# Second layer: the part of older states is added to the first product on VectorE instead of by an identity product on TensorE

## The chip, the cores and the metric

The kernel runs on one core of a Trainium2 chip. The metric is the device time of one launch in microseconds; the number that counts is the median over several runs. A core has TensorE (PE, matrix products into PSUM), VectorE (DVE), ScalarE (ACT), GpSimd (POOL) and SyncE (SP, which issues DMAs). Each engine works through its own instructions in order; they wait for each other through semaphores.

## What is computed

Four layers, each applied to a group-normalised copy of the image and added back to it: an attention over regions, a diffusion layer, a second attention over regions, and a convolution. The batch is 8 images of 56 x 56 pixels with 256 channels, in float32. The change touches the second layer alone:

```
h = h0 = s                                        # s: the normalised input
Dx, Dy, Ax, Ay, Bx, By, E, D, c0, ...             # coefficients per pixel and channel, made once per image
for _ in range(5):
    prev = h
    h = D * (c0 * h0 - 2.0 * E * h + cm_x * roll(h, 1, axis=2) + cp_x * roll(h, -1, axis=2)
             + cm_y * roll(h, 1, axis=3) + cp_y * roll(h, -1, axis=3))
    h = h + D * (2.0 * DT) * s
    h0 = prev
out = relu(bn(h))
```

A step thus has five terms with the present state `h` (itself, two neighbours in x, two neighbours in the channel) and one term made of older things, `D*c0*h0 + D*2*DT*s`, called the rest here.

## The kernel before, in words

Channels lie on the 128 partitions, two per partition, so a chunk of 4 image rows is 2 x 224 = 448 elements on each partition (`A1`). An image has 14 chunks. All five steps of a chunk are done in place while the chunk is on chip. A chunk has a parity `p`; two chunks are in work at once, one at its steps 0, 1, 2 and the one before it at its steps 3 and 4, and the coefficients of the next chunk are made in the same stretch. The order is written out by hand: every engine has a function `turn(r)` that is unrolled for r = -2 to 14, and the engines meet by semaphores only. Turn r is counted here from the first product of step 0 of chunk r (line 1739) to that of the next chunk.

One step of one chunk goes through four engines:

- VectorE (`step`, lines 1730 to 1747) multiplies the five coefficient planes with the state: `prod[p]` is 5 planes of 448. For step 0 the state is read from SBUF in two halves (L1739, 1120 elements each); for steps 1 to 4 it is read from PSUM (L1746, 2240 elements). Its completion counts up `v_made[p]`.
- TensorE (`sums`, lines 814 to 833) waits for `v_made[p]` and adds the planes up in a PSUM bank, with shifts in x done by addressing and shifts in the channel done by shift matrices: plane 0 (L821), planes 1 and 2 shifted (L822, L823), the wrapped edges (L825), the rest from `hcopy` (L827, with a wait for `rest_made1` before it), plane 4 in halves (L830) and plane 3 in halves (L832, L833). Each float32 product appears in the trace as two records (x2). L821, L822, L823, L825, L827 and L830 use the identity. The last counts up `summed[p]`.
- ScalarE (`copy`, L1308) copies the new state to `hcopy` for steps 0 to 2 and counts up `h_evac[p]`, for which the next product of VectorE waits (step 4 waits for `summed` itself).
- GpSimd (`rest`, L1899 and L1901) makes out of the copy of the state of step k-2 the rest for step k, in place in `hcopy`, and counts up `rest_made1[k-1]`. For steps 0 and 1 the rest comes from the input (`source`, L1886 to L1892).

The order of VectorE in a turn is: step 0 of chunk r, Sobel sums of chunk r+2 (L1677 to L1681), step 3 of chunk r-1, the shares of chunk r+1 (L1686 to L1694), its flux (L1701), step 1 of chunk r, the scaled flux (L1707, L1708), step 4 of chunk r-1, the coefficients of chunk r+1 (L1718 to L1727), step 2 of chunk r, one denominator (L1670). The order of TensorE is: flux (L801), sums 0 of chunk r, one convolution batch if the table `CONVS` has one for this turn (L790, 72 records), sums 3 of chunk r-1, sums 1 of chunk r, a second batch if there is one, sums 4 of chunk r-1, the coefficient turn (L811), sums 2 of chunk r. `CONVS` puts two batches in turns 0, 1, 3 and 7 and one in turns 4, 5, 6 and 8; turns 2 and 9 to 13 have none. GpSimd does in a turn: differences of chunk r+2 (L1859 to L1868), flux of r+1 (L1878 to L1880), rest 4 of r-1, rest 2 of r, source of r+1, rest 3 of r, and the join into the residual (L1908). The source of chunk r+1 waits for sums 3 of chunk r-1 before it writes (L1888).

`dve.drain()` makes VectorE finish what it has begun before its next instruction starts; it stands where an instruction reads what the one before it wrote.

Of the kernel before, what the change touches and what calls it, by code (L numbers as in the profile page):

```python
# [7 lines left out]
ALU = mybir.AluOpType  # L8
# [8 lines left out]
P = 128  # L17
# [52 lines left out]
E1 = ROWS1 * W  # L70
A1 = 2 * E1
TERMS = 5
# [36 lines left out]
def build_blocks(nc, x, w0_qkv, b0_qkv, w0_lepe, b0_lepe, w0_out, b0_out,  # L109
# [4 lines left out]
    with ExitStack() as ctx:  # L114
# [8 lines left out]
        def stage(name, per, credit=0):  # L123
            stages.append(Stage(ctx.enter_context(nc.semaphore(name)), per, credit))
            return stages[-1]
# [14 lines left out]
        bank = ctx.enter_context(nc.psum_tensor("bank", [P, 8, 512], F32))  # L140
# [38 lines left out]
        ident = mat[:, 0, :]  # L179
# [93 lines left out]
        def pair_of(region, at, n=1):  # L273
            return [region[:, at + k * A1:at + (k + 1) * A1] for k in range(n)]

        attw = att[:, :, :].rearrange("p a n -> p (a n)")
        coef = [scratch[:, k * TERMS * A1:(k + 1) * TERMS * A1].rearrange("p (t n) -> p t n", t=TERMS) for k in range(2)]
        prod = [scratch[:, (2 + k) * TERMS * A1:(3 + k) * TERMS * A1].rearrange("p (t n) -> p t n", t=TERMS) for k in range(2)]
        hcopy = [pair_of(scratch, (4 * TERMS + 2 * k) * A1, 2) for k in range(2)]
# [10 lines left out]
        def adv_rows(which, c):  # L290

            y = c.n * ROWS1 % RING
            return adv[which][:, :, y:y + ROWS1, :]

        def batch(b):

            y, n = GROUPS[b // 4]
            return y, n, b % 4 // 2, b % 2, {2: 0, 3: 4}.get(b, 2 + 4 * (b % 2))

        def batches_for(c):  # L300

            return 4 * sum(y <= c.n * ROWS1 + ROWS1 - 1 for y, _ in GROUPS)

        def half(a):
            return a.rearrange("p (q n) -> p q n", q=2)

        def edges(a):

            v = a[:, 0:(A1 - W + 1) * 2].rearrange("p (k n) -> p n k", k=2)
            return v[:, 0:A1 - W + 1:W, :]  # L310

        def lines(a):
            return a.rearrange("p (l x) -> p l x", x=W)
# [13 lines left out]
        passed = ctx.enter_context(nc.semaphore("passed"))  # L327
# [36 lines left out]
        rest_made1 = [stage(f"rest_made1_{k}", CH1) for k in range(4)]  # L364
        v_made = [stage(f"v_made{p}", CH1 * STEPS // 2) for p in range(2)]
# [410 lines left out]
        def pe_layer1(pe, img):  # L776
            def conv(b):

                y0, n, which, q, at = batch(b)
                d = (diag, diag_g1)[which]  # L780
                if b >= 4:
                    pe.wait_ge(*conv_evac.at(img, b - 3 if b < 6 else b - 1))
                    pe.sem_inc(passed, 1)
                for t in range(TAPS):
                    for i in range(2):
                        g = slice(64 * i, 64 * i + 64)
                        for j in range(2):
                            s = i ^ j
                            y = y0 + n * s + t // 3
                            m = pe.matmul(bank[64 * j:64 * j + 64, at + s, 0:n * W], lhsT=d[g, t, q, g], rhs=xnp[g, q, y:y + n, t % 3:t % 3 + W],  # L790
                                          start=t == 0, stop=t == TAPS - 1)
                m.then_inc(conv_mm.sem, 1)

            def flux(c, p):

                pe.wait_ge(*conv_evac.at(img, batches_for(c)))
                if c.back(1):
                    pe.wait_ge(*cy_in.at(img, c.n))
                pe.sem_inc(passed, 1)
                for q in range(2):  # L800
                    m = pe.matmul(bank[:, 4, q * E1:(q + 1) * E1], lhsT=mat[:, 4 + q, :], rhs=adv_rows(1, c)[:, 1 - q], start=True, stop=True)  # L801
                m.then_inc(ey_mm.sem, 1)

            def turn_coef(c):

                pe.wait_ge(*cy_in.at(img, c.n + 1))
                if c.back(1):
                    pe.wait_ge(*cy_evac.at(img, c.n))
                pe.sem_inc(passed, 1)
                for q in range(2):  # L810
                    m = pe.matmul(bank[:, 5, q * E1:(q + 1) * E1], lhsT=mat[:, 2 + q, :], rhs=half(cy_src)[:, q, :], start=True, stop=True)  # L811
                m.then_inc(cy_mm.sem, 1)

            def sums(c, p, k):

                pe.wait_ge(*v_made[p].at(img, STEPS * c.m + k + 1))
                if k == 0 and c.back(2):
                    pe.wait_ge(*y1_ready.at(img, c.n - 1))
                pe.sem_inc(passed, 1)
                h = bank[:, p, 0:A1]  # L820
                pe.matmul(h, lhsT=ident, rhs=prod[p][:, 0, :], start=True, stop=False)  # L821
                pe.matmul(lines(h)[:, :, 1:W], lhsT=ident, rhs=lines(prod[p][:, 1, :])[:, :, 0:W - 1], start=False, stop=False)  # L822
                pe.matmul(lines(h)[:, :, 0:W - 1], lhsT=ident, rhs=lines(prod[p][:, 2, :])[:, :, 1:W], start=False, stop=False)  # L823
                wrap = prod[p][:, 1:3, :].rearrange("p t n -> p (t n)")[:, W - 1:]
                pe.matmul(lines(h)[:, :, 0:W:W - 1], lhsT=ident, rhs=edges(wrap), start=False, stop=False)  # L825
                pe.wait_ge(*rest_made1[max(k - 1, 0)].at(img, c.n + 1))
                pe.matmul(h, lhsT=ident, rhs=hcopy[p][k % 2 if k > 0 else 1], start=False, stop=False)  # L827
                g = half(prod[p][:, 4, :])
                for q in range(2):
                    pe.matmul(half(h)[:, q], lhsT=ident, rhs=g[:, 1 - q], start=False, stop=False)  # L830
                s = half(prod[p][:, 3, :])
                pe.matmul(h[:, 0:E1], lhsT=mat[:, 2, :], rhs=s[:, 1, :], start=False, stop=False)  # L832
                pe.matmul(h[:, E1:A1], lhsT=mat[:, 3, :], rhs=s[:, 0, :], start=False, stop=True).then_inc(summed[p].sem, 1)  # L833

            def turn(r):
                p, o = r.p, 1 - r.p
                todo = CONVS.get(r.n, ())
                if r.next(1):
                    flux(r.next(1), o)
                if r.next(0):  # L840
                    sums(r.next(0), p, 0)
                for b in todo[0:1]:
                    conv(b)
                if r.next(-1):
                    sums(r.next(-1), o, 3)
                if r.next(0):
                    sums(r.next(0), p, 1)
                for b in todo[1:]:
                    conv(b)
                if r.next(-1):  # L850
                    sums(r.next(-1), o, 4)
                if r.next(1):
                    turn_coef(r.next(1))
                if r.next(0):
                    sums(r.next(0), p, 2)

            pe.wait_ge(*diag_made.at(img, 3))
            pe.wait_ge(*edges_made.at(img, 2))
            pe.sem_inc(passed, 1)
            for r in range(-2, CH1 + 1):  # L860
                turn(Chunk(0, r))
# [804 lines left out]
        def dve_layer1(dve, img):  # L1666
# [63 lines left out]
            def step(c, p, k):  # L1730

                if k == 0:
                    dve.wait_ge(*cy_evac.at(img, c.n + 1))
                    if c.back(2):
                        dve.wait_ge(*summed[p].at(img, STEPS * c.m))
                    dve.sem_inc(passed, 1)
                    for q in range(2):
                        f = xnp[:, q, bass.ds(c.n * ROWS1 + 1, ROWS1), 1:W + 1].unsqueeze(1).to_broadcast([P, TERMS, ROWS1, W])
                        m = dve.tensor_tensor(prod[p][:, :, q * E1:(q + 1) * E1].rearrange("p t (y x) -> p t y x", x=W),  # L1739
                                          coef[p][:, :, q * E1:(q + 1) * E1].rearrange("p t (y x) -> p t y x", x=W), f, ALU.mult)  # L1740
                else:
                    if k < 4:
                        dve.wait_ge(*h_evac[p].at(img, 3 * c.m + k))
                    else:
                        dve.wait_ge(*summed[p].at(img, STEPS * c.m + k))
                    m = dve.tensor_tensor(prod[p], coef[p], bank[:, p, 0:A1].unsqueeze(1).to_broadcast([P, TERMS, A1]), ALU.mult)  # L1746
                m.then_inc(v_made[p].sem, 1)

            def turn(r):
                p, o = r.p, 1 - r.p  # L1750
# [433 lines left out]
```

## Time and profile before

| | us |
|---|---|
| median of 3 runs | 13437.48 (13433.64 to 13444.06) |
| time of the profiled execution | 13428.11 |
| its span, first to last instruction | 13426.4 |

| engine | busy us | share of the span |
|---|---|---|
| PE | 11266.7 | 84% |
| DVE | 9711.3 | 72% |
| ACT | 5358.4 | 40% |
| POOL | 4458.6 | 33% |

The mean granted clock of TensorE is 0.905 of full speed. Busy shares are means over stages with different limits, and the second layer is one stage of the four in each of the 8 images, so it has to be read from windows of its own. A row of busy windows gives the window in us from the start of the span, its length, the busy time and (in brackets) the number of instructions of PE, PEld (the weight loads, which overlap PE), DVE, ACT and POOL, the granted clock of PE, the DMA share and GB/s. A row of a timeline gives start and length in us, engine, line, operation and shapes; x2 or x4 are so many records in one row. "Idle before" in a row is the time in which the engine did nothing just ahead of that instruction, and what stands behind the arrow ended it. The end of an instruction can lie behind the start of the next, since they are pipelined.

### The profile page before, as it was taken

How to read it: one execution, taken by the hardware profiler on the slowest of the kernel's cores; microseconds unless marked ns; L12 is line 12 of the kernel's file. 1: busy time of each engine (PE TensorE's matmuls, PEld its weight loads, DVE VectorE, ACT ScalarE, POOL GpSimd, SP SyncE). 2: the span in 40 equal slices, each digit the busy share in tenths (PEclk: the TensorE clock that was granted, in tenths of full speed). 3: DMA queues.
4: the chain of work that ended last, by engine and by line, in shares of the span. 5: the costliest groups of instructions: out<-in, count | busy, mean ns of one | idle time of the engine just before them, and what ended most of it. 6: DMA issues, size and time to landing. Idle time of an engine off the chain costs nothing. (4 is left out here: it accounts for less than half of the span.)

```text
span 13426.4 us, 285997 instructions
## 1 busy us (share of the span) xinstructions
PE 11266.7 (84%) x84552; PEld 7389.4 (55%) x84552; DVE 9711.3 (72%) x27618; ACT 5358.4 (40%) x14853; POOL 4458.6 (33%) x5472
## 2 busy tenths in 40 slices
PE   6889788897888878888788887889878898788978
PEld 3655446554565545655456554565546555465546
DVE  4988469884697847977479774897649976498851
ACT  3642246423463235632356222562226522365222
POOL 1225322353223432234322433224332243322532
PEclk8989889898898988989899998989988899898998
DMA  3110421004210052100522005210051101411022
GB/s 84 54 33 1 107 84 55 26 1 126 73 55 20 1 134 71 54 14 7 134 69 63 1 21 134 62 56 1 31 135 57 50 1 43 131 54 44 1 67 69
DMA packets 1125689, 746.73 MB, mean 56 GB/s; under 512 B 584307, under 2 KB 1069891, under 8 KB 1120451
## 3 DMA queue, kind: packets, MB, share of 16 engines
q1 hardware_dynamic: 937714, 574.36, 15.4%
q10 hardware_dynamic: 137680, 80.36, 2.1%
q0 software_dynamic: 49152, 77.26, 2.0%
q8 instruction: 659, 10.80, 0.3%
q14 instruction: 484, 3.96, 0.1%
HBM read 522.58 MB, written 208.75 MB: 54 GB/s over the span
## 5 line engine op out<-in xcount | busy, mean ns | idle before, releaser
L1588 DVE MATCH_REPLACE8 scratch<-scratch 128x256 f32<-128x256 f32 x6272 | 2493.4, 408 | 0.0
L1584 DVE MAX8 scratch<-scratch 128x8 f32<-128x256 f32 x6272 | 2182.7, 410 | 341.5 <-ACT scratch L1173 338.6
L1802 POOL TENSOR_TENSOR scratch<-scratch 128x256 f32<-128x256 f32 x1568 | 1140.4, 727 | 3264.6 <-ACT scratch L1181 3264.6
L1746 DVE TENSOR_TENSOR scratch<-scratch,bank 128x2240 f32<-128x2240 f32 x448 | 1112.5, 2483 | 287.9 <-ACT scratch L1308 152.0
L966 PE MATMUL bank<-w3s,xnp 128*120 128x256 bf16 x9072 | 1129.9, 275 | 155.1 <-ACT diag_g L1145 58.9
L966 PEld LDWEIGHTS bank<-w3s,xnp 128*120 128x120 bf16 x9072 | 986.5, 136 | 295.7 <-issue 295.7
L668 PE MATMUL bank<-mat,scratch 128*128 128x128 f32 x3136 | 712.4, 312 | 443.5 <-POOL scratch L1802 429.2
L1185 ACT ACTIVATE scratch<-bank 128x256 f32<-128x256 f32 x1568 | 595.5, 380 | 1137.9 <-PE bank L668 1087.4
L546 POOL DMA_DIRECT2D xnp<-v_dram x1536 | 796.8, 519 | 721.1 <-PE bank L908 327.5
L695 PE MATMUL bank<-vpad,diag 128*128 128x448 f32 x2016 | 996.9, 631 | 22.7 <-ACT att L1193 15.9
L1308 ACT ACTIVATE scratch<-bank 128x448 f32<-128x448 f32 x336 | 182.6, 543 | 1842.3 <-PE bank L833 1842.3
L1435 DVE TENSOR_SCALAR scratch<-bank,bias 128x392 f32<-128x392 f32 (+1 forms) x360 | 223.6, 650 | 919.5 <-PE bank L635 529.5
L675 PE MATMUL bank<-scratch 128*64 128x32 f32 x12544 | 739.5, 242 | 148.7 <-ACT scratch L1185 121.1
L821 PE MATMUL bank<-scratch,mat 128*128 128x448 f32 x1120 | 555.0, 578 | 356.6 <-DVE scratch L1746 288.0
L675 PEld LDWEIGHTS bank<-scratch 128*64 128x64 f32 x12544 | 562.0, 152 | 527.9 <-issue 298.9
L1180 ACT ACTIVATE scratch<-scratch 128x256 f32<-128x256 f32 x1568 | 780.8, 498 | 0.0
L1181 ACT ACTIVATE scratch<-scratch 128x256 f32<-128x256 f32 x1568 | 779.9, 497 | 0.0
L1179 ACT ACTIVATE scratch<-scratch 128x32 f32<-128x32 f32 x1568 | 498.6, 318 | 560.8 <-issue 244.6
L668 PEld LDWEIGHTS bank<-mat,scratch 128*128 128x128 f32 x3136 | 366.2, 150 | 642.8 <-POOL scratch L1802 265.7
L635 PE MATMUL bank<-xnp,w0t 128*128 (+1 forms) x1344 | 620.5, 613 | 52.9 <-ACT xnp L987 40.7
L1739 DVE TENSOR_TENSOR scratch<-scratch,xnp 128x1120 f32<-128x1120 f32 x224 | 425.0, 1936 | 324.0 <-ACT scratch L1312 324.0
L1899 POOL TENSOR_TENSOR scratch<-scratch,att 128x448 f32<-128x448 f32 x336 | 412.7, 1228 | 737.4 <-ACT scratch L1308 716.8
(251 smaller groups left out, 24018.8 us busy)
## 6 DMA issues: line engine op xcount, KB each, us to landing
scratch<-k_dram SPq DMA_DIRECT2D x1568, 64.0 KB, 1.9
scratch<-v_dram SPq DMA_DIRECT2D x1568, 64.0 KB, 2.1
xnp<-v_dram POOLq DMA_DIRECT2D x1536, 49.0 KB, 2.6
scratch<-k_dram SPq DMA_DIRECT2D x768, 49.0 KB, 2.5
diag_g<-k_dram SPq DMA_DIRECT2D x768, 49.0 KB, 2.5
scratch<-in_x SPq DMA_DIRECT2D x63, 448.0 KB, 8.0
res_dram<-att SPq DMA_DIRECT2D x16, 1568.0 KB, 6.9
q_dram<-scratch SPq DMA_DIRECT2D x56, 448.0 KB, 2.5
```

The source lines that it names most:

```text
L546: pool.dma_start(v2g[TOK2 * (t % 2):TOK2 * (t % 2) + TOK2, s, i, t // 2], v2_dram[bass.ds(ids[i * TOPK + t], 1)].rearrange("r t c -> (r t) ...
L635: mm = pe.matmul(bank[:, m, 0:n], lhsT=weight(l, q, kind, a), rhs=region_view(xnp[:, q, 1:H + 1, 1:W + 1], l, i), start=q == 0, stop=q == 1)
L668: t = pe.transpose(bank[:, 4, c * P:(c + 1) * P], ee[:, j, c * P:(c + 1) * P], ident)
L675: m = pe.matmul(bank[64 * a:64 * a + 64, 5 + s, j * HD:(j + 1) * HD], lhsT=pt[:, j % 2, c, a * 64:a * 64 + 64], rhs=vg[:, v, c, a * P + 32 ...
L695: m = pe.matmul(bank[:, 7, 0:BLK[0]], lhsT=diag[:, t, a, :], rhs=region_view(VP0[:, a, t // 3:t // 3 + H, t % 3:t % 3 + W], 0, row), start ...
L966: m = pe.matmul(o, lhsT=x, rhs=w3s[:, t, q, :], start=n == 0, stop=n == 6 * TAPS - 1)
L1180: act.activation(er[:, j, :], rem[:, s, j, :], ACT.Exp, bias=nmax[:, s, j:j + 1])
L1181: act.activation(ee[:, j, :], sc_sb[:, s, j, :], ACT.Exp, bias=nmax[:, s, j:j + 1]).then_inc(exped.sem, 1)
L1584: dve.max(best[:, s, j, 8 * k:8 * k + 8], src[:, j]).then_inc(step, 1)
L1588: dve.match_replace(rem[:, s, j], best[:, s, j, 8 * k:8 * k + 8], src[:, j], REMOVED).then_inc(step, 1)
L1746: m = dve.tensor_tensor(prod[p], coef[p], bank[:, p, 0:A1].unsqueeze(1).to_broadcast([P, TERMS, A1]), ALU.mult)
L1802: pool.tensor_tensor(ee[:, j, :], ee[:, j, :], er[:, j, :], ALU.subtract).then_inc(kept.sem, 1)
```

## The change

In each of the five steps of each chunk, TensorE's product of the rest with the identity (L827) goes, and with it the wait for `rest_made1` on TensorE. VectorE, behind its five-plane product, waits for the same semaphore, drains, and adds the rest to plane 0 in place (448 elements); `v_made` is counted up by this add and no longer by the product.

```diff
@@ sums, on TensorE
                 pe.matmul(lines(h)[:, :, 0:W:W - 1], lhsT=ident, rhs=edges(wrap), start=False, stop=False)
-                pe.wait_ge(*rest_made1[max(k - 1, 0)].at(img, c.n + 1))
-                pe.matmul(h, lhsT=ident, rhs=hcopy[p][k % 2 if k > 0 else 1], start=False, stop=False)
                 g = half(prod[p][:, 4, :])
@@ step, on VectorE
-                        m = dve.tensor_tensor(prod[p][:, :, q * E1:(q + 1) * E1].rearrange("p t (y x) -> p t y x", x=W),
+                        dve.tensor_tensor(prod[p][:, :, q * E1:(q + 1) * E1].rearrange("p t (y x) -> p t y x", x=W),
                                           coef[p][:, :, q * E1:(q + 1) * E1].rearrange("p t (y x) -> p t y x", x=W), f, ALU.mult)
...
-                    m = dve.tensor_tensor(prod[p], coef[p], bank[:, p, 0:A1].unsqueeze(1).to_broadcast([P, TERMS, A1]), ALU.mult)
-                m.then_inc(v_made[p].sem, 1)
+                    dve.tensor_tensor(prod[p], coef[p], bank[:, p, 0:A1].unsqueeze(1).to_broadcast([P, TERMS, A1]), ALU.mult)
+                dve.wait_ge(*rest_made1[max(k - 1, 0)].at(img, c.n + 1))
+                dve.sem_inc(passed, 1)
+                dve.drain()
+                own = prod[p][:, 0, :]
+                dve.tensor_tensor(own, own, hcopy[p][k % 2 if k > 0 else 1], ALU.add).then_inc(v_made[p].sem, 1)
```

## Rows read from the trace of the kernel before

**Rows 1.** Busy windows, turns 0 to 13 of the fifth image, one row a turn, turns 6 and 8 left out.

```profile
7480.15:7510.60 30.45, 25.12 (x188) 13.38 (x187) 26.13 (x25) 8.48 (x16) 15.57 (x16) 0.93 0.00 1
7510.60:7551.91 41.31, 41.31 (x251) 24.69 (x250) 27.16 (x28) 10.12 (x19) 12.83 (x11) 0.97 0.00 1
7551.91:7584.36 32.45, 26.27 (x95) 17.55 (x95) 31.56 (x28) 6.62 (x13) 18.08 (x17) 0.95 0.00 1
7584.36:7623.88 39.52, 39.50 (x249) 23.76 (x248) 29.15 (x29) 10.01 (x19) 18.81 (x17) 1.00 0.00 1
7623.88:7655.69 31.81, 30.96 (x168) 19.84 (x168) 28.39 (x27) 8.37 (x16) 17.46 (x17) 1.00 0.00 1
7655.69:7688.21 32.52, 31.68 (x172) 20.34 (x171) 29.02 (x28) 8.37 (x16) 18.08 (x17) 1.00 0.00 1
...
7720.60:7759.99 39.39, 38.55 (x247) 23.34 (x246) 29.04 (x27) 10.12 (x19) 18.70 (x17) 1.00 0.00 1
...
7791.80:7823.91 32.11, 26.92 (x97) 17.83 (x96) 31.22 (x28) 6.62 (x13) 19.07 (x17) 0.95 0.00 1
7823.91:7857.24 33.33, 27.74 (x99) 18.29 (x98) 32.45 (x28) 6.51 (x13) 18.90 (x17) 0.95 0.00 0
7857.24:7890.94 33.70, 26.10 (x99) 17.34 (x98) 32.27 (x28) 6.51 (x13) 20.13 (x20) 1.00 0.00 0
7890.94:7920.37 29.43, 24.87 (x97) 16.97 (x95) 26.73 (x24) 5.00 (x10) 13.71 (x12) 1.00 0.00 1
7920.37:7969.13 48.76, 40.13 (x144) 26.64 (x144) 17.48 (x9) 4.10 (x8) 11.35 (x10) 0.97 0.00 0
```

**Rows 2.** Busy windows, the same stage summed over all eight images.

```profile
sum 3912.88, PE 3536.44 PEld 2242.51 DVE 3183.39 ACT 860.70 POOL 1906.81; mean PE 442.05 PEld 280.31 DVE 397.92 ACT 107.59 POOL 238.35
```

**Rows 3.** Timeline of PE in turn 13: one sums and the next's start.

```profile
7925.39 0.92 PE L821 MATMUL bank<-scratch,mat 128*128 128x448 f32 x2
7926.14 0.90 PE L822 MATMUL bank<-scratch,mat 128*128 128x440 f32 x2
...
7927.76 1.00 PE L827 MATMUL bank<-scratch,mat 128*128 128x448 f32 x2
7928.59 0.92 PE L830 MATMUL bank<-scratch,mat 128*128 128x224 f32 x4
...
7930.11 0.92 PE L821 MATMUL bank<-scratch,mat 128*128 128x448 f32 x2
```

**Rows 4.** Timeline of DVE in turn 11.

```profile
7873.33 0.63 DVE L1694 TENSOR_TENSOR att<-att 128x448 f32<-128x448 f32 x1 [0.26 <-issue]
7873.87 0.61 DVE L1701 TENSOR_TENSOR att<-att,bank 128x448 f32<-128x448 f32 x1
7874.40 2.48 DVE L1746 TENSOR_TENSOR scratch<-scratch,bank 128x2240 f32<-128x2240 f32 x1
7876.80 1.33 DVE L1707 TENSOR_TENSOR vpad<-vpad,att 128x448 f32<-128x448 f32 x1
...
7879.75 2.49 DVE L1746 TENSOR_TENSOR scratch<-scratch,bank 128x2240 f32<-128x2240 f32 x1
7882.33 0.39 DVE L1718 TENSOR_TENSOR vpad<-att,vpad 128x224 f32<-128x224 f32 x1
```

**Rows 5.** Timeline of turn 8, DVE and POOL.

```profile
7767.67 1.33 POOL L1901 TENSOR_TENSOR scratch<-scratch,att 128x448 f32<-128x448 f32 x1
...
7779.93 2.49 DVE L1746 TENSOR_TENSOR scratch<-scratch,bank 128x2240 f32<-128x2240 f32 x1 [0.55 <-PE bank L833]
7780.07 1.07 POOL L1890 TENSOR_TENSOR scratch<-att,xnp 128x448 f32<-128x448 f32 x1 [2.01 <-PE bank L833]
```

**Rows 6.** Timeline of DVE in turn 0.

```profile
7496.71 0.63 DVE L1707 TENSOR_TENSOR vpad<-vpad,att 128x448 f32<-128x448 f32 x1 [3.50 <-ACT att L1279]
```

**Rows 7.** Line 821: records' least, median and longest ns; then one in turn 9.

```profile
L821 PE MATMUL bank<-scratch,mat x1120: 538/540/1088, 922.7 to 12884.2; 128*128 128x448 f32 x187
...
7809.81 1.45 PE L821 MATMUL bank<-scratch,mat 128*128 128x448 f32 x2 [2.95 <-DVE scratch L1746]
```

## Prediction

> **What bounds the kernel now.** The page's busy shares (PE 84%, DVE 72%) are means over four layers, so I read the second layer by busy windows, one for each turn of the fifth image. Its 14 turns last 489 us, and the eight images together 3912.88 us of the span [rows 2], 29% of it: the images are alike, so one image times eight is the sum. In the rows of single turns one looks for the engine whose busy time fills the turn [rows 1]:
>
> - Turns 1, 3 and 7 (two convolution batches): PE is busy 41.31 of 41.31, 39.50 of 39.52, 38.55 of 39.39 us, DVE 27 to 29. PE bounds them.
> - Turns 4, 5, 6 and 8 (one batch; turns 6 and 8 repeat turns 5 and 4 to within 0.13 us): PE 31.0 to 31.7 of 31.8 to 32.5, DVE 28.4 to 29.0. PE bounds them, but DVE has only some 3.4 us left.
> - Turns 2, 9, 10 and 11 (none): DVE is busy 31.56 of 32.45, 31.22 of 32.11, 32.45 of 33.33, 32.27 of 33.70; PE 26 to 28. DVE bounds them.
> - Turn 0 and turn 12 are bounded by neither throughout; turn 13 is the run-out, with DVE at 17.48 of 48.76 and PE at 40.13.
>
> So the two engines that the change trades between are nearly level, and the change takes from the one and gives to the other in all turns.
>
> **What goes from PE.** One identity product of 448 columns in each step. From one sums to the next in an undisturbed row of them is 7930.11 - 7925.39 = 4.72 us [rows 3]. L827 to L830 is 0.83 us, but part of that is the weight load that stands exposed behind the short edge product, and L830 inherits it; from L821, with the same 448 columns, to L822 it is 0.75. I take 0.75 a step, 3.75 a turn, with 0.83 as the other end. The wait that went from PE cost nothing; the one that came to DVE is below.
>
> **What comes to DVE.** A wait, a drain and an add of 448 float32, both operands in SBUF. The nearest operation is L1694, same form: 0.63 long, and the next starts 0.54 after it [rows 4]. The drain: without one the instruction behind a big product starts 2.40 after it (7874.40 to 7876.80), 0.08 ahead of its recorded end; with wait, semaphore count and drain behind it, which is exactly the new sequence, L1718 starts 2.58 after it (7879.75 to 7882.33), 0.09 behind its end. So the drain costs 0.17 and the add 0.54: 0.71 a step, 3.55 a turn, the lower end. (L1694 itself has 0.26 of idle behind a drain; with that value it is 0.88 a step.)
>
> That is the price when GpSimd is quiet. L1707, an operation of the same size with two SBUF inputs, takes 1.33 where GpSimd's two-input operations run beside it and 0.63 where not [rows 4, 6]; products that read PSUM stay at 2.48 to 2.49. An add that meets GpSimd thus costs 0.70 more. GpSimd is busy 18 to 20 us of a turn that DVE bounds [rows 1], over half of it. But where the add comes between a product and another SBUF operation that meets GpSimd today (steps 1, 2 and 4), it takes that meeting over rather than adding one; I count two of five as new. So 3.55 + 2 x 0.70 = 4.95, say 5.0 us a turn; with none 3.55, with all five 7.05.
>
> The Trainium skill, "VectorE: DVE Perf Modes", section "The DRAIN you can't avoid", says that the pipe is emptied behind each operation anyway and that a semaphore costs nothing extra. By that the explicit drain would be free, the add 0.54 a step and 2.7 a turn. The 0.17 between the two starts above speaks against it here.
>
> **The wait moved to DVE.** Behind it in DVE's queue stands everything else of the turn, so a late rest would stop the engine that bounds. It isn't late: the rest for step 4 in turn 8 ends at 7769.00, the product of step 4 at 7779.93 + 2.49 = 7782.42, 13.4 us later [rows 5]. The others are made of a state two steps back and have as much. I cost it at nothing; the cover is that distance.
>
> **The chain of one step.** Product, sums, copy, next product: DVE adds 0.09 + 0.62 = 0.71 ahead of the sums, PE gives 0.75 back. That is nought, so where two chunks' chains set the pace nothing changes.
>
> **The sum, for one image.**
> Turns 2, 9, 10, 11: DVE-bound, + 5.0 each: +20.0. Their mean goes from 32.9 to 37.9 us.
> Turns 4, 5, 6, 8, now 128.5 together: PE would fall to about 27.5, DVE becomes the bound. With DVE's present busy time (28.7), 1.0 idle as in the former group, and 5.0, it is 34.7. But DVE's busy time is 28.4 to 29.0 here and 31.2 to 32.5 in the former group with the same instructions: PE's lateness holds GpSimd's source back (L1890 sat 2.01 for sums 3 [rows 5]) so that it misses DVE. Once DVE bounds, these turns should look like the former, 37.9. I take 36.8, two thirds of the way: 147.2, +18.7.
> Turns 1, 3, 7: PE's floor is 41.31 - 3.75 = 37.6, 35.8 and 35.6, DVE's level is 37.9. The higher holds: 37.9 three times against 120.2: -6.5.
> Turn 0: three adds, 2.1 us; DVE waits 3.50 us for ScalarE [rows 6], which hides one or two: +1.0. Turn 12: 2.7 us idle hides part: +3.5. Turn 13: PE runs five sums back to back, 5 x 0.75 = 3.75 less, and the chain holds some of it: -3.0.
> Together +33.7 an image, x 8 = +270 us. On the profiled execution's 13428 us that gives 13698, 2.0% more; the median of the runs shown is 9 us above that execution, so 13707.
>
> **The ends.** Light: no new meeting with GpSimd (3.55) and turns 4 to 8 at 28.7 + 1.0 + 3.55 = 33.2. That is +14.2, +4.3, -3.75 x 3 (PE-bound still), +0.7, +2, -3.75: +6 an image, 13,485. Heavy: 7.05 a turn, every turn of the two groups at DVE's 40.0, the others likewise: +28, +31, 0, +2, +5.6, -1: +66, 13,965.
>
> **Rivals.**
> 1. *PE's relief decides (the other side).* Turns with batches are 7 of 14 and run on PE. The change pays if DVE's cost d per turn is small: turns 2 and 9 to 11 give 4d, turns 4, 5, 6, 8 give 4(29.7 + d - 32.1), turns 1, 3, 7 give -11.25, the rest about d - 4. That is 9d - 25, nought at d = 2.8, or 0.56 a step. For it: the drain may be hidden as the page says, d = 2.7, 13,430, and each add that merely displaces a meeting lowers d. Against it: 0.71 a step is read from the same sequence of instructions, and no row shows an add of this size below 0.54. Same or faster: 0.07.
> 2. *Light*, as above, 13,485: 0.14. For it: the product before each add lasts 2.4 us and reads PSUM, in which GpSimd can run ahead freely.
> 3. *Heavy*, 13,965: 0.10. For it: a longer DVE turn shifts against GpSimd in ways that can't be read from here.
> 4. *The clock.* PE gets idler; in turns 2 and 9 with PE idle a fifth of the time, the granted clock is 0.95 and in turns 3 to 8 it is 1.00 [rows 1]; after 2.95 us idle the two records of L821 take 1.45 instead of 0.92, and its longest record is 1088 ns against 540, the 1.2 against the 2.4 GHz level [rows 3, 7]. If a fifth of the PE work of the seven turns with batches ran at 1.2 GHz, that would be some 6 us a turn on PE, whose floor of 36 in turns 1, 3, 7 would pass DVE's level by 4; with half of that in the four others, +20 an image on top, 13,870. Against: between a sums and the product that needs it DVE has 10 us of other work. 0.06.
> 5. *The rest is late on DVE:* 2 us for each of 12 turns, 13,890; the 13.4 us of distance speak against it. 0.03.
>
> The forecast has 0.60 and, taken alone, 13,570 to 13,860. The range that holds 8 in 10 takes in part of the light and of the clock case: 13,520 to 13,900. A change under 0.2% (27 us) can hardly be told from none in this kernel: slower 0.93, same 0.04, faster 0.03.
>
> **What would show it.** Busy windows of the same turns: turns 2 and 9 to 11 at 36.5 to 39 us with DVE under 1.5 us idle, turns 4, 5, 6, 8 DVE-bound at 35 to 38 with PE near 27.5; turns 1, 3, 7 shorter than before, 37 to 39; turn 13 shorter. The new adds at 0.62, some at 1.3, starting 0.09 behind the product, and no idle time ascribed to GpSimd before them. A sums at 3.97 us from start to start. The forecast is wrong if turns 4 to 8 stay under 33 us, if the adds' mean is over 1.2, or if an add waits for L1901.

## The result and the profile after

The changed kernel takes 13558.81 us (median of 4, 13546.72 to 13568.65) against 13439.33 in the runs of before beside it: ratio 1.0089, 95% interval 1.0071 to 1.0106. It is slower, by 0.9% where 2.0% was forecast; the time lies inside the range of 13,520 to 13,900 but well below the forecast of 13,707.

The profiled execution took 13555.87 us with a span of 13553.9, 127.5 more than before. The busy windows of the changed kernel, turns 0 to 13 of the fifth image, answer to [rows 1] (window, length, busy time and count of PE, PEld, DVE, ACT and POOL, granted clock, DMA share, GB/s):

```profile
7547.96:7580.39 32.43, 24.96 (x184) 13.31 (x183) 27.99 (x29) 8.50 (x16) 15.58 (x16) 0.89 0.00 1
7580.39:7618.17 37.78, 37.78 (x241) 22.99 (x239) 31.34 (x33) 10.12 (x19) 12.49 (x11) 0.95 0.00 1
7618.17:7654.23 36.06, 22.74 (x84) 15.76 (x84) 34.95 (x32) 6.63 (x13) 21.17 (x19) 0.93 0.00 0
7654.23:7691.07 36.84, 36.84 (x240) 22.32 (x239) 31.35 (x33) 10.02 (x19) 16.91 (x15) 0.97 0.01 1
7691.07:7725.42 34.35, 28.58 (x154) 18.27 (x154) 33.24 (x32) 8.38 (x16) 21.35 (x19) 0.94 0.00 1
7725.42:7758.57 33.15, 29.72 (x163) 19.03 (x162) 32.04 (x33) 8.38 (x16) 18.51 (x17) 0.96 0.00 1
...
7791.66:7829.73 38.07, 38.07 (x240) 23.20 (x239) 32.10 (x34) 10.13 (x19) 15.60 (x15) 0.94 0.00 1
7829.73:7865.62 35.89, 27.23 (x154) 17.44 (x154) 34.78 (x33) 8.38 (x16) 21.36 (x19) 0.98 0.01 1
7865.62:7900.35 34.73, 25.21 (x89) 17.10 (x88) 33.62 (x34) 6.62 (x13) 17.94 (x17) 0.89 0.00 0
7900.35:7936.28 35.93, 26.82 (x90) 17.79 (x89) 34.82 (x33) 6.51 (x13) 17.97 (x17) 0.88 0.00 1
7936.28:7970.35 34.07, 24.70 (x87) 16.95 (x86) 32.96 (x34) 6.52 (x13) 18.55 (x19) 0.85 0.00 0
7970.35:8003.35 33.00, 25.22 (x88) 16.99 (x87) 29.04 (x28) 5.01 (x10) 11.69 (x11) 0.85 0.00 1
8003.35:8052.46 49.11, 39.08 (x128) 25.63 (x128) 21.86 (x16) 4.11 (x8) 11.38 (x10) 0.86 0.00 0
```

The reader is to see two things. In turns 4, 5, 6 and 8 the engine that fills the turn has changed: DVE is busy 33.24 of 34.35 us in turn 4, PE only 28.58. In turns 1, 3 and 7 it has not: PE is busy for the whole of each, at a granted clock of 0.94 to 0.97, and DVE for 31.3 to 32.1 us. The turns of the fifth image in their three groups, and the other three, from windows like these of each kernel in this study (us):

| kernel | 2, 9-11 | 4, 5, 6, 8 | 1, 3, 7 | 0 | 12 | 13 | sum |
|---|---|---|---|---|---|---|---|
| before | 131.6 | 128.5 | 120.2 | 30.5 | 29.4 | 48.8 | 489.0 |
| changed | 140.8 | 136.5 | 112.7 | 32.4 | 33.0 | 49.1 | 504.5 |
| PE's product gone, no add | 126.5 | 126.8 | 113.9 | 31.4 | 28.5 | 41.1 | 468.2 |
| adds, PE's product kept | 147.6 | 143.0 | 123.0 | 33.2 | 34.0 | 52.1 | 532.8 |
| drains only | 131.3 | 128.5 | 120.1 | 32.3 | 32.3 | 48.5 | 493.0 |
| add reads PSUM | 134.9 | 135.7 | 112.4 | 32.4 | 31.0 | 47.7 | 494.1 |
| GpSimd quiet, before | 109.0 | 124.2 | 115.8 | 30.3 | 26.2 | 47.7 | 453.3 |
| GpSimd quiet, changed | 119.7 | 115.4 | 106.5 | 29.2 | 27.1 | 44.3 | 442.2 |

The sum rose by 15.5 us, times eight is 124 of the span's 127.5: nearly all of the loss is in this stage. The images of one kernel are alike to 0.5 us here, except with the adds alone (529.3 to 532.8 an image), PE's product gone (468.2 in six images, 471.5 and 474.7 in two) and the add that reads PSUM (492.2 in seven, 494.0 in the fifth); where it matters the mean of the eight is given beside.

Timeline of VectorE in turn 9 of the changed kernel, which answers to [rows 4]:

```profile
7865.62 3.27 DVE L1737 TENSOR_TENSOR scratch<-scratch,xnp 128x1120 f32<-128x1120 f32 x2
7868.96 0.65 DVE L1749 TENSOR_TENSOR scratch<-scratch 128x448 f32<-128x448 f32 x1
...
7872.78 2.48 DVE L1744 TENSOR_TENSOR scratch<-scratch,bank 128x2240 f32<-128x2240 f32 x1
7875.33 0.63 DVE L1749 TENSOR_TENSOR scratch<-scratch 128x448 f32<-128x448 f32 x1
7875.88 2.95 DVE L1684 RECIPROCAL att<-att 128x448 f32<-128x448 f32 x1
...
7881.39 2.48 DVE L1744 TENSOR_TENSOR scratch<-scratch,bank 128x2240 f32<-128x2240 f32 x1
7883.94 1.18 DVE L1749 TENSOR_TENSOR scratch<-scratch 128x448 f32<-128x448 f32 x1
7885.04 1.54 DVE L1705 TENSOR_TENSOR vpad<-vpad,att 128x448 f32<-128x448 f32 x1
```

From the product's start to the next operation is 7875.88 - 7872.78 = 3.10 us, where it was 2.40 without the add: 0.70 a step, as read off beforehand (0.71). The add of step 1 takes 1.18: it meets GpSimd. Over the run the adds are like this, and no idle time stands before them: the wait on VectorE binds nowhere.

```profile
L1749 DVE TENSOR_TENSOR scratch<-scratch x560: 624/626/1261, 922.2 to 13012.0; 128x448 f32<-128x448 f32 x187
its engine sat idle before it (us, times) until:
who waited for it (us, times):
  PE bank L821: 683.4, 216
```

### The profile page after: what moved, and what is told of

Read it like the earlier page. It is cut to its first block and busy times, and to the rows that moved or that the text cites. A ratio compares the mean times of both kernels' runs of the same rounds, so it can differ in the third digit from the quotient of the medians.

```text
span 13553.9 us, 285437 instructions
## 1 busy us (share of the span) xinstructions
PE 11063.1 (82%) x83432; PEld 7273.5 (54%) x83432; DVE 10067.0 (74%) x28178; ACT 5363.1 (40%) x14853; POOL 4471.1 (33%) x5472
## 5 line engine op out<-in xcount | busy, mean ns | idle before, releaser
L821 PE MATMUL bank<-scratch,mat 128*128 128x448 f32 x1120 | 624.4, 643 | 683.4 <-DVE scratch L1749 683.4
L635 PE MATMUL bank<-xnp,w0t 128*128 (+1 forms) x1344 | 620.0, 612 | 53.0 <-ACT xnp L985 40.7
L821 PEld LDWEIGHTS bank<-scratch,mat 128*128 128x128 f32 x1120 | 199.7, 207 | 817.8 <-issue 816.4
```

## The experiments

### TensorE's relief alone

```diff
                 pe.wait_ge(*rest_made1[max(k - 1, 0)].at(img, c.n + 1))
-                pe.matmul(h, lhsT=ident, rhs=hcopy[p][k % 2 if k > 0 else 1], start=False, stop=False)
```

> The identity product of the rest goes from TensorE and nothing comes to VectorE (the rest is left out of the sum; GpSimd still makes it). It shows TensorE's relief alone. Theory A (GpSimd's meetings are set by who is late): in turns 4, 5, 6, 8 VectorE's busy time rises from 28.7 towards the 32 us of turns 2 and 9 to 11 once TensorE is early, so those turns stay at 31 us or more. Theory B (the two groups of turns differ for another reason, and VectorE keeps its own busy time): they fall to 29.5 to 30. Both: turns 2 and 9 to 11 unchanged within 0.5 us, turns 1, 3, 7 shorter by 3.7 each. A gives some 12 us less an image, 13,340 in all; B some 20 less, 13,280.

Measured 13308.07 us, ratio 0.9909 (0.9892 to 0.9925). Busy windows of this kernel, turns 4, 9 and 13:

```profile
7536.91:7569.15 32.24, 27.19 (x154) 17.44 (x154) 31.00 (x27) 8.38 (x16) 20.47 (x19) 0.97 0.00 1
7701.32:7733.07 31.75, 24.03 (x90) 16.76 (x89) 31.01 (x28) 6.63 (x13) 18.18 (x17) 0.95 0.00 1
7824.55:7865.61 41.06, 32.44 (x128) 22.77 (x128) 17.48 (x9) 4.11 (x8) 11.38 (x10) 1.00 0.00 0
```

Turn 4 did not get shorter (31.81 before). PE's busy time fell from 30.96 to 27.19 us and VectorE's rose from 28.39 to 31.00 with the same 27 instructions. Turns 5, 6 and 8 became shorter by 1.0, 0.5 and 0.7 us, so the four are at 31.7 us in the mean, theory A's "31 us or more" and not theory B's 29.5 to 30. VectorE's busy time rose in turns 4, 6 and 8 (to 31.0, 31.0 and 30.3); in turn 5 it did not (28.4), and there TensorE was busy 29.9 of 31.5 us at a granted clock of 0.93. So theory A holds in three turns of four.

Three things were not expected. The turns that VectorE bounds fell too, by 5.1 us the four (4.1 in the mean of the eight images). Turns 1, 3 and 7 became shorter by 2.1 us each, not 3.7: TensorE is busy throughout them, at a granted clock of 0.93 to 0.97 where it had been 0.97 to 1.00. And turn 13 became shorter by 7.7 us, with the granted clock at 1.00 throughout it. The windows are of the fastest of four runs, at 13,268 us, so they show some 5 us an image more gain than the median, which lies halfway between the totals of the two theories.

### VectorE's adds alone

```diff
+                pe.matmul(h, lhsT=ident, rhs=hcopy[p][k % 2 if k > 0 else 1], start=False, stop=False)
                 g = half(prod[p][:, 4, :])
```

This is put into the changed kernel.

> VectorE's wait, drain and add as in the changed kernel, and TensorE keeps its identity product as well (the rest is then counted twice). It shows VectorE's cost alone. Turns 2 and 9 to 11, which VectorE bounds, should stand where the changed kernel has them (35.2 us in the mean, against 32.9 before); turns 1, 3, 7 should be at 39 to 42 us, as TensorE has its full work and each sums starts 0.7 later. If the relief of TensorE had nothing to do with the mean of turns 2 and 9 to 11, they agree within 0.5 us. In all 13,700.

Measured 13783.87 us, ratio 1.0261 (1.0240 to 1.0281). The time is 84 us above the expected 13,700. Turns 2 and 9 to 11 are at 36.9 in the mean, not at the changed kernel's 35.2: the adds alone cost them 4.0 us each, and TensorE's relief gives 1.7 back. The fifth image is a high one here; over all eight the mean is 36.3, so 3.4 for the adds and 1.1 back. Either way the relief does have to do with these turns. Turns 1, 3 and 7 are at 40.7 to 41.6 as expected.

### The drain alone

```diff
                 m.then_inc(v_made[p].sem, 1)
+                dve.drain()
```

This is put into the kernel before.

> The kernel before with a drain behind each product of VectorE, nothing else. The rows say that a drain puts the next start 0.17 us later: five in a turn are 0.85 us in turns 2 and 9 to 11, some 0.5 us in turns 4, 5, 6, 8, nothing in 1, 3, 7; with that, 5 us an image, 13,480. The rule that the pipe is emptied anyway says nothing changes: 13,437.

Measured 13452.27 us, ratio 1.0012 (1.0002 to 1.0022). The timeline of this kernel shows the drain itself:

```profile
7868.13 2.49 DVE L1746 TENSOR_TENSOR scratch<-scratch,bank 128x2240 f32<-128x2240 f32 x1 [0.17 <-issue]
7870.71 1.03 DVE L1670 SCALAR_TENSOR_TENSOR att<-att 128x448 f32<-128x448 f32 x1
```

From start to start 2.58 us. In the kernel before, the same pair of lines stands 2.40 to 2.41 us apart all 96 times: 0.18 for the drain. The Trainium skill ("VectorE: DVE Perf Modes", "The DRAIN you can't avoid") says that the next operation does not start until the pipe is empty, and also that one which is not held back starts earlier. The second is this case: without a drain the start lies 0.08 us ahead of the recorded end, so there was something for the drain to cost.

But the turns that VectorE bounds did not lengthen (131.3 against 131.6 us the four, where the expectation had 0.85 more for each): their busy time even fell, from 31.9 to 31.3 us a turn. The 4 us an image that the sum rose stand in turns 0 and 12 (+1.9 and +2.9), at granted clocks of 0.89 and 0.90 where it had been 0.93 and 1.00. The price of a drain in its own place is as read; its price in the turn is not the sum of the places.

### An add that can't meet GpSimd

```diff
-                dve.tensor_tensor(own, own, hcopy[p][k % 2 if k > 0 else 1], ALU.add).then_inc(v_made[p].sem, 1)
+                dve.tensor_tensor(own, own, bank[:, p, 0:A1], ALU.add).then_inc(v_made[p].sem, 1)
```

> The changed kernel, but the add reads the state in PSUM instead of the rest in SBUF (the rest is left out of the sum), so that the add has one SBUF operand and can't meet GpSimd. If meetings are a stock of their own for each operation, what the adds lost to GpSimd (mean 0.709 against 0.62, 0.09 x 70 adds = 6 us an image) is gained: 50 us faster than the changed kernel, 13,510. If an add only takes over a meeting that a neighbour would have had, the neighbours take it back: within 15 us of the changed kernel's 13,559.

Measured 13477.99 us, ratio 1.0031 (1.0020 to 1.0042) to before, where the changed kernel has 1.0089: 0.58%, 78 us less, where 50 were expected if the meetings are the adds' own. All 560 adds now take 0.62 us. The neighbours don't take the meetings back; the idea that an add only displaces one falls. The gain, 12.0 us in the mean of the images, is more than the adds' own lengthening (6 us by their mean of 0.709 us). In turns 2 and 9 to 11 it is 5.8, of which the adds' lengthening is 4.2; 5.1 stand in turns 12 and 13, at granted clocks of 0.94 and 0.92 instead of 0.85 and 0.86. With adds that can't meet GpSimd the change costs a third of what it does.

### GpSimd made quiet, with and without the change

```diff
+        def tiny(pool, out_, a, b, op):
+
+            return pool.tensor_tensor(out_[..., 0:1], a[..., 0:1], b[..., 0:1], op)
...
-                pool.tensor_tensor(h, h, a0[p], ALU.mult)
+                tiny(pool, h, h, a0[p], ALU.mult)
```

and so for each two-input operation of `pool_layer1`.

> The kernel before with all of GpSimd's two-input operations in the second layer cut to one column (differences, flux, source, rest and join are left out but for that column), everything else and all waits kept. Both theories need it as the base for the next run. If the lengthened operations of VectorE come from meeting GpSimd's reads, turns 2 and 9 to 11 lose VectorE's excess of some 7 us and end at TensorE's 27 to 28 us instead of 32.9, the operations of 448 elements all at 0.62; turns with batches stay at TensorE's time. That is some 22 us less an image, 13,260. If the lengthening has another cause, the kernel is at 13,400 or more.

> The changed kernel with the same cut of GpSimd's operations. Theory A (the change loses because GpSimd's reads have already used up VectorE's room): with them gone VectorE has 25.6 + 5 x 0.71 = 29.2 us in a turn, turns 4, 5, 6, 8 fall from 31.5 to 29.5, turns 1, 3, 7 by 3.7, turns 2 and 9 to 11 rise by 2; 8 to 10 us less an image than the run before this, some 70 us faster than it, so the sign of the change turns round. Theory B (0.71 a step is what decides, with or without GpSimd): turns 2 and 9 to 11 rise by 3.5 and the others gain no more than with GpSimd; it is slower than the run before this by 50 us or more.

Measured 13133.51 us (ratio to before 0.9771, 0.9757 to 0.9785) and 13041.83 us (0.9706, 0.9692 to 0.9720). Against each other the change is now 92 us faster: with GpSimd quiet its sign turns round. Both runs leave out most of GpSimd's results. The first gained 300 us where some 175 were expected; turns 2 and 9 to 11 came to 27.3 us, but the turns with batches fell as well, by 1.1 to 1.5 us each. Between the two, turns 2 and 9 to 11 rose by 2.7 us each (expected 2), turns 4, 5, 6 and 8 fell by 2.2 and turns 1, 3 and 7 by 3.1. Busy windows of the first, turns 2, 4 and 9:

```profile
7403.05:7431.31 28.26, 25.59 (x94) 17.73 (x94) 24.41 (x28) 6.63 (x13) 3.00 (x12) 0.94 0.00 1
7470.49:7501.22 30.73, 30.73 (x168) 19.90 (x168) 24.44 (x28) 8.49 (x16) 3.58 (x14) 1.00 0.00 1
7633.03:7659.86 26.83, 24.65 (x98) 17.39 (x97) 24.46 (x28) 6.63 (x13) 6.00 (x15) 1.00 0.00 1
```

and of the second, the same turns:

```profile
7350.50:7380.48 29.98, 23.43 (x85) 16.32 (x85) 27.55 (x32) 6.63 (x13) 2.92 (x12) 0.89 0.00 1
7415.90:7444.48 28.58, 25.98 (x153) 16.98 (x153) 27.47 (x32) 8.38 (x16) 4.57 (x13) 1.00 0.00 1
7567.29:7596.40 29.11, 24.25 (x90) 16.58 (x89) 27.57 (x34) 6.63 (x13) 5.34 (x16) 0.94 0.00 1
```

VectorE's work by itself is 24.4 us a turn, and 27.6 with the adds, whatever the turn. What its busy time has above that is what meeting GpSimd costs:

| us a turn | 2, 9-11 | 4, 5, 6, 8 |
|---|---|---|
| before | 31.9 - 24.4 = 7.5 | 28.7 - 24.4 = 4.3 |
| changed | 34.1 - 27.6 = 6.5 | 33.0 - 27.6 = 5.4 |
| PE's product gone, no add | 30.7 - 24.4 = 6.3 | 30.2 - 24.4 = 5.8 |
| adds, PE's product kept | 35.6 - 27.6 = 8.0 | 34.0 - 27.6 = 6.4 |

In the first group the adds alone raise it by 0.5 in this image, but over the eight images the fourth row has 7.1, and they lower it by 0.3. TensorE's relief lowers it by 1.2 without the adds, and with them by 1.5 (0.6 over the eight images). In the changed kernel half of the adds in the first group are lengthened; their mean is 0.836 us, which is 1.05 us a turn above 0.62 each. So of the 6.5 us the operations that were there before lose some 5.5, 2.0 less than in the kernel before.

Half of these 2.0 us is in the two products of step 0: in turns 2 and 9 to 11 their mean goes from 2.18 to 1.66 us each (1.33 with GpSimd quiet). Either half of the change does part of it: with PE's product gone and no add it is 1.85, with the adds and PE's product kept 1.85 as well. The timelines show what goes with it. GpSimd and VectorE at the start of turn 9, before:

```profile
7791.62 1.27 POOL L1859 TENSOR_TENSOR vpad<-xnp 128x648 f32<-128x648 f32 x1
7792.84 2.23 POOL L1860 TENSOR_TENSOR vpad<-xnp 128x448 f32<-128x448 f32 x1
...
7791.80 4.45 DVE L1739 TENSOR_TENSOR scratch<-scratch,xnp 128x1120 f32<-128x1120 f32 x2 [2.08 <-ACT scratch L1312]
```

and GpSimd in the changed kernel, where the same two products start at 7865.62 and take 3.27:

```profile
7862.47 1.27 POOL L1861 TENSOR_TENSOR vpad<-xnp 128x648 f32<-128x648 f32 x1
7863.69 1.52 POOL L1862 TENSOR_TENSOR vpad<-xnp 128x448 f32<-128x448 f32 x1
```

The differences of a later chunk begin 0.2 us ahead of the products before, and 3.2 us ahead after. They stand behind the join, which waits for ScalarE's copy of the sums of step 4, and come earlier within the turn. In the kernel with the adds and PE's product kept they begin 3.15 us ahead in this turn too, and the products take 3.27 there: for this turn the adds suffice. Over turns 2 to 10 of the fifth image in five kernels the two go together closely: the pair of products takes 4.4 to 4.5 us where the differences begin 0.2 ahead, 4.57 at 0.45, 3.80 at 0.84, 3.51 at 1.67 and at 2.05, and 3.27 from 2.77 to 3.18 (in one turn they begin 0.15 behind it, and it takes 3.68). That the change shifts VectorE's losses by this alone was not tried by a run of its own.

### Adds only where TensorE bounds

The next five put a condition around both halves of the change (`k` is the step, a chunk's steps 3 and 4 lie in the next turn):

```diff
+        def on_vector(c, k):
+
+            return c.n + (k > 2) in (1, 3, 7)
...
+                if not on_vector(c, k):
+                    pe.wait_ge(*rest_made1[max(k - 1, 0)].at(img, c.n + 1))
+                    pe.matmul(h, lhsT=ident, rhs=hcopy[p][k % 2 if k > 0 else 1], start=False, stop=False)
```

> VectorE adds the rest only in the steps of turns 1, 3 and 7, which TensorE bounds with two convolution batches; in all other steps TensorE keeps its identity product. If turns are bounded each by its own engine, these three keep the 7.5 us that they gained in the changed kernel and the others stay as they were: -60 us, 13,380, faster than both kernels. If the gain of those turns is only handed on (VectorE arrives earlier at turns that it bounds itself), still the same; but if the shifted meetings with GpSimd in turns 2, 4 and 8 take it back, as they did in the run without TensorE's product, it is within 20 us of 13,437.

Measured 13416.64 us, ratio 0.9989 (0.9980 to 0.9998): within 20 us of before, but not for the reason expected. Turns 2, 4 and 8 took nothing back (they are the same to 0.02 us). Turn 1 gained 3.0 us, turn 3 and turn 7 only 0.2 each. TensorE in turn 3 of this kernel waits for the add of step 1 (here L825 is the first product of the sums):

```profile
7604.07 0.99 PE L825 MATMUL bank<-scratch,mat 128*128 128x448 f32 x2 [1.87 <-DVE scratch L1757]
```

The same turn in the changed kernel is at 36.84 us, without a wait of TensorE. There the products of step 0 took 3.3 us, here 4.6. A turn's gain thus depends on where its neighbour has left the engines.

```diff
+            turn = c.n + (k > 2)
+            return turn in (1, 3, 7) or turn in (4, 5, 6, 8) and k in (1, 3)
```

> As the run before this, and in turns 4, 5, 6 and 8 VectorE adds in two of the five steps (1 and 3). TensorE then has 31.8 - 1.5 = 30.3 us there, VectorE 28.7 + 1.0 + 1.4 = 31.1. If VectorE's busy time holds still, 3 us an image less than the run before this, 13,355. If it rises by the meetings with GpSimd, as in the run without TensorE's product (28.7 to 31.0), these turns end at 32 to 33 and it is 5 to 20 us slower than the run before this.

Measured 13480.33 us, ratio 1.0032 (1.0020 to 1.0044), 64 us above the run before: turns 4, 5, 6 and 8 went from 128.5 to 134.4 us, VectorE's busy time from 28.4 to 29.0 up to 32.1 to 33.2. The turns are at 33.1 to 34.2, not 32 to 33. The meetings decide again, and by more than expected.

### Adds where the product leads

From the two engines' timelines of the kernel before I took, for each step of the fifth image, the time from the end of VectorE's product to the start of its sums (us):

| turn | step 0 | step 3 | step 1 | step 4 | step 2 |
|---|---|---|---|---|---|
| 1 | 4.15 | 8.39 | 3.77 | 8.21 | 7.01 |
| 2 | 0.15 | 0.15 | 0.15 | 1.34 | 0.14 |
| 3 | 0.15 | 4.51 | 1.42 | 8.21 | 7.08 |
| 4 | 0.14 | 4.50 | 1.41 | 2.03 | 0.37 |
| 13 | 2.46 | 1.45 | 1.45 | 2.03 | 1.45 |

0.15 is the hand-over itself: there TensorE had waited. Turn 7 is like turn 3, turns 5, 6 and 8 like 4 (with 0.7 to 0.8 in step 2), turns 9 to 11 like 2 (with 0.15 in step 4 of turn 11).

```diff
+            return c.n + (k > 2) in (1, 3, 7) and k in (2, 4)
```

> VectorE adds only in steps 2 and 4 of turns 1, 3 and 7. In the kernel before, the products of these steps end 7.0 to 8.2 us ahead of the sums that need them, and VectorE then waits 9 us for the end of the turn. Theory (an add is free where its product leads its sums by more than the add's 0.71 us, and costs where it doesn't): all six identity products are gained, 6 x 0.75 = 4.5 us an image in turns 1, 3, 7 and nothing lost elsewhere: 36 us, 13,400. If instead any shift of VectorE against GpSimd costs what it brings, it is within 15 us of 13,437.

Measured 13436.66 us, ratio 1.0003 (0.9994 to 1.0012): nothing. Turns 1, 3 and 7 became shorter by 2.0 us together, not 4.5. The sums of step 2 stand behind the coefficient turn, which releases step 0 of the next turn; their 0.75 us come off in a turn whose start VectorE sets (the lead there stays 0.15). In this image the rest was lost where the code is unchanged: turn 0 took 32.1 us at a granted clock of 0.89 instead of 30.5 at 0.93, and turn 13 49.9 at 0.93 instead of 48.8 at 0.97. Summed over the eight images of this execution, the second layer is still 11.5 us shorter than before, while all that lies outside it, untouched by the edit, is 20 us longer; the same sum is 10 us longer in the run of turns 1, 3 and 7, and 1 in the run at the end of this section. Differences of this size outside the layer stand against gains of the same size in it.

```diff
+            return c.n + (k > 2) in (1, 3, 4, 5, 6, 7, 8) and k in (2, 4)
```

> The same two steps in turns 4, 5, 6 and 8 as well. There step 4's product leads by 2.03 us, step 2's by 0.4 to 0.8, and VectorE has some 3 us of the turn left, of which two adds take 1.4 and the shorter turn 1.5. By the lead, step 4 gains 0.75 and step 2 about nothing: 3 us an image less than the run before this, 13,375. By the meetings with GpSimd (which raised VectorE's busy time there by 2 us as soon as TensorE was early), these turns come out at 32 to 33 and it is 10 us or more slower than the run before this.

Measured 13510.94 us, ratio 1.0055 (1.0041 to 1.0069). Turn 4 of this kernel:

```profile
7669.99:7704.02 34.03, 29.02 (x160) 18.75 (x161) 32.53 (x30) 8.38 (x16) 20.62 (x19) 0.98 0.00 1
```

It is 74 us above the run before, and turns 4, 5, 6 and 8 are at 34.0 to 35.1 us, above the 32 to 33 expected. Two adds of 0.62 us raised VectorE's busy time by 4.1 us in this turn: 2.9 of them are meetings. A lead of 2 us did not cover an add here.

```diff
+            turn = c.n + (k > 2)
+            return turn == 1 or turn in (3, 7) and k in (2, 4) or turn == 13 and k in (3, 4)
```

> VectorE adds where the product led its sums in the kernel before: all five steps of turn 1 (3.8 to 8.4 us), steps 2 and 4 of turns 3 and 7 (7.1 and 8.2), steps 3 and 4 of chunk 12 in turn 13 (1.5 and 2.0), nowhere else. 11 identity products of 0.75 us are 8.25 us an image at most: 13,371. If turn 13's two are lost to the chain of the last chunk or to the granted clock, 13,383.

Measured 13402.36 us, ratio 0.9976 (0.9967 to 0.9985): 0.24% faster than before, outside noise, and 1.1% faster than the changed kernel; 13,371 was expected, or 13,383 if turn 13 failed. Half of the 8.25 us an image came: turns 1, 3 and 7 are at 115.6 us against 120.2, turn 13 at 46.9 against 48.8, turn 0 at 32.1 against 30.5. More than half of what turns 1, 3 and 7 gained is turn 1's (2.8 of 4.6). It is the fastest of the kernels here that compute the whole result, though its interval overlaps that of the adds in turns 1, 3 and 7 (0.9980 to 0.9998).

## Why the prediction was right or wrong

**What goes from PE, what comes to DVE in its own place: right.** A sums goes from 4.72 to 3.97 us from start to start (8017.46 to 8021.43 in turn 13), 0.75 as taken; the step costs VectorE 0.70 to 0.71. The wait costs nothing.

**"I count two of five as new. So 3.55 + 2 x 0.70 = 4.95, say 5.0 us a turn": wrong.** In turns 2 and 9 to 11 it is +2.3 (9.2 the four, forecast 20.0), below even the 3.55 that I called the lower end. The own price came as taken (27.6 - 24.4 = 3.2 us of busy time), and the adds' own meetings near it (1.05 us a turn, forecast 1.4). What the sum had at nothing is the rest: the operations that were there before lost 2.0 us a turn less to GpSimd. 3.2 + 1.05 - 2.0 is 2.2, and busy time rose by 34.1 - 31.9 = 2.2. I had taken the bound engine's busy time for a constant that one adds to. TensorE's relief, to which I gave nothing in turns that VectorE bounds, is part of it: 1.1 us of turn length over the eight images (1.7 in the fifth), 1.0 without the adds.

**"I take 36.8, two thirds of the way": mechanism right, level wrong.** Turns 4, 5, 6 and 8 did change from TensorE's to VectorE's. That VectorE's busy time there rises when TensorE is early was shown by the run without TensorE's product (28.7 to 30.2 us in the mean, though not in turn 5). But the level to which they were to rise was the mis-sized one of the line above, 37.9 instead of 35.2, and they came to 34.1: +8.0 us, forecast +18.7.

**"Turns 1, 3, 7: ... DVE's level is 37.9. The higher holds": the number right by luck, the engine wrong.** They took 37.8, 36.8 and 38.1 us, -7.5 against the forecast -6.5. But they are still TensorE's: PE is busy for all of each, DVE for 31.3 to 32.1 us. VectorE's level never held them. What kept them 3.7 us above the sum of PE's floors (37.6 + 35.8 + 35.6 = 109.0) goes with the granted clock, 0.95, 0.97 and 0.94, where turns 3 and 7 had 1.00 before. At the start of turn 7 two records of L822 take 1.67 us, and 0.90 one sums later:

```profile
7792.03 1.67 PE L822 MATMUL bank<-scratch,mat 128*128 128x440 f32 x2
...
7798.76 0.90 PE L822 MATMUL bank<-scratch,mat 128*128 128x440 f32 x2
```

With GpSimd quiet the changed kernel has these turns at a clock of 1.00, and they take 35.1, 35.4 and 36.0 us, again PE's. So my rival of the clock was at work in these turns, by a few us an image, though not to the size that I gave it.

**Turn 13, "-3.0": wrong.** It is +0.3. The five sums back to back did shrink, but then the last two, alone with VectorE's chain, ran at a lower granted clock (0.72 over 18 us, 0.89 before). The last sums of the changed kernel and the window around the last two:

```profile
8042.96 1.83 PE L821 MATMUL bank<-scratch,mat 128*128 128x448 f32 x2 [3.37 <-DVE scratch L1749]
...
8033.00:8051.00 18.00, 12.91 (x32) 7.99 (x32) 3.66 (x3) 0.86 (x2) 0.00 (x0) 0.72 0.00 0
```

1.83 us for the two records is the 1.2 GHz level (0.92 at 2.4 GHz in [rows 3]), behind 3.37 us in which TensorE was idle. The clock of turn 13 was 0.97 before, 0.86 here, and 1.00 in the run without product and add, where the turn took 41.1 us. Both kernels have the same 128 records of PE in it, busy 39.08 us here and 32.44 there: 6.6 of the 8.0 us between the two turns are the clock's. The length of the idle stretches does not tell which clock comes: in the kernel before and in the run without product and add the last two sums wait the same 3.25 and 2.67 us, and the clock over them was 0.89 and 1.00. What sets it is open.

**Turn 0** +2.0 (forecast +1.0) and **turn 12** +3.6 (+3.5). Turn 12's number is right by another make-up: VectorE's busy time rose by 2.3 us, not by 5.0 with 1.5 hidden, and its idle time by 1.3, at a granted clock of 0.85 instead of 1.00.

The two mis-sized groups are 10.8 and 10.7 us of the 18.2 by which the sum of an image was too high (33.7 against 15.5), turn 13 is 3.3 the other way. **Of the rivals**, the light case was nearest in its total (13,485) and wrong in its make-up: it had turns 1, 3, 7 and 13 lower, turns 4 to 8 at 33.2, and turns 2 and 9 to 11 still above what they came to. "PE's relief decides" is what happens with GpSimd quiet, but not by the hidden drain that I gave as its reason.

**What stays open:** why adds and relief together lower the losses of VectorE's other operations in the turns that it bounds. The earlier differences of GpSimd fit the half of it that is in step 0, and no run moved them alone; and what the granted clock followed.

## What to carry to other kernels

When two engines trade work, the busy time of the receiver is not its work plus the new work: what it loses to an engine that shares its reads depends on who is late, and it moves whenever the engines shift against each other in time. Measure the bare work once with the third engine quiet; here it told 24.4 us of work in 31.9 us of busy time, and that the change would pay without the meetings. Choose, too, where to move work: places where the receiver's result lies waiting for microseconds and the giver's end releases the next turn. 11 of 70 adds, chosen so, made the kernel 0.24% faster where all 70 made it 0.9% slower, but a long lead was no guarantee: six adds with leads of 7 to 8 us gave nothing in the time.

## What the runs showed of the hardware

- An operation of VectorE with two SBUF inputs and 448 elements takes 0.62 us alone and 1.2 to 1.55 beside a two-input operation of GpSimd; in this stage that is up to 7.5 us in a turn of 33. With GpSimd's operations cut to a column it vanishes. The Trainium skill states such a contention ("SBUF — State Buffer", "Summary: rules for kernel authors"), there as a full block of the second until the first is finished; the lengthening of 0.6 to 0.9 us here is less than one operation of GpSimd lasts (1.1 to 1.3 us), which fits. The kernel before was 2.3% faster with GpSimd quiet.
- Two products of step 0 (1120 elements each, both inputs in SBUF) take 2.57 us together with GpSimd quiet and 3.27 to 4.57 beside its differences, by how far ahead these began.
- A drain behind a product of 2240 elements puts the next start 0.18 us later (2.58 against 2.40).
- The last two sums of turn 13, each behind 2.7 to 4.0 us without work for TensorE, ran at granted clocks between 0.72 and 1.00 over their stretch, the two ends of it in the changed kernel and in the run without product and add; code that no edit had touched (turn 0) took 30.5 us at 0.93 and 32.1 at 0.89.
